# Biases put into PSUM by ScalarE instead of multiplied in by TensorE, in an adaptive-LayerNorm block

## The diff under test

ScalarE now copies a bias tile into b_k, b_q, b_y and b_f before each pair, and all products are added to what is there. One matmul at the start opens each bank. The bias rows, their halves and the selector matrices are gone; the row of b_f is loaded with the other rows of a batch. ScalarE writes h (scale and shift applied) whole in float32 and copies its high half; GpSimd subtracts for the low half, where VectorE did it before. q stays whole in float32, as does M, and their product is one float32 matmul. y's residual stays a product of h's halves with the identity. y is no longer normalised by ScalarE: VectorE subtracts the mean and multiplies by the gain, then multiplies by the root and adds x and shift. The orders and lags of the slots of all engines are changed too.

```diff
 # ScalarE
+            def make_h(at):
+                act.wait_ge(S["xt_psum"], p + 1)
+                ...
+                for cc in range(DC):
+                    last = a.activation(h[:, r % 2, cc], b_tr[:, cc * TOK:(cc + 1) * TOK], ACT.Identity,
+                                        bias=cs[:, kb, C_SA + cc:C_SA + cc + 1], scale=cs[:, kb, C_CA + cc:C_CA + cc + 1])
             def h_high(at):
-                for cc in range(DC):
-                    last = a.activation(h_hi[:, r % RING, cc], b_tr[:, cc * TOK:(cc + 1) * TOK], ACT.Copy,
-                                        scale=ca[:, (r // PPB) % 2, cc:cc + 1])
+                a.activation(h_hi[:, r % RING], h[:, r % 2], ACT.Copy).then_inc(S["hi_ready"], 1)
+            def seed_k(at):
+                if reused(p, 1):
+                    act.wait_ge(S["k_ready"], p)
+                ...
+                a.activation(b_k[:].rearrange("p (t d) -> p t d", t=PAIR),
+                             k_bias[:].unsqueeze(1).to_broadcast([P, PAIR, D]), ACT.Copy).then_inc(S["k_seeded"], 1)
+            def seed_q(at):   # waits for q_ready, copies q_bias into b_q
+            def seed_y(at):   # waits for x1_ready, copies y_bias into b_y
+            def seed_f(at):   # waits for res_ready, copies the batch's row B_F of bc into b_f
-            def q_high(at):
-                a.activation(q_hi[:, r % 4].rearrange("p c t -> p (c t)"), q_t[:, r % 2], ACT.Copy
-            def normalised_y(at):
-                act.wait_ge(S["shift_ready"], p + C_Y + 1)
-                y = [y_bank(p)[:, t * D:(t + 1) * D] for t in range(PAIR)]
-                normalised(y, y, N_Y, r + C_Y).then_inc(S["z_ready"], 1)
-            def select_a(at):
-                a.activation(sel_a[:, bb], selector(b), ACT.Copy)
 # GpSimd
+            def h_low(at):
+                pool.wait_ge(S["hi_ready"], p + 1)
+                g.tensor_tensor(h_lo[:, r % RING], h[:, r % 2], h_hi[:, r % RING].bitcast(F32), ALU.subtract
-            def q_low(at):
 # TensorE
-            def project(dst, lhs_rhs, bias):
-                mm(dst, *bias, start=True, stop=False)
+            def add_to(dst, lhs, rhs, last=False, is_transpose=False):
+                return mm(dst, lhs, rhs, start=False, stop=last, is_transpose=is_transpose, skip_group_check=True)
+            def project(dst, lhs_rhs):
                 for j, (lhs, rhs) in enumerate(lhs_rhs):
-                    last = mm(dst, lhs, rhs, start=False, stop=(j == len(lhs_rhs) - 1))
+                    ins = add_to(dst, lhs, rhs, last=(j == len(lhs_rhs) - 1))
             def project_y(at):
+                pe.wait_ge(S["y_seeded"], p + 1)
-                    mm(dst, sel_b[:, kb, 0:P], rows[:, RY:RY + D], start=True, stop=False)
                     for cc in range(DC):
-                        mm(part, h_hi[:, k, cc, tok], ident_r[:], start=False, stop=False)
-                        mm(part, h_lo[:, k, cc, tok], ident_r[:], start=False, stop=False)
+                        add_to(part, h_hi[:, k, cc, tok], ident_r[:])
+                        add_to(part, h_lo[:, k, cc, tok], ident_r[:])
                     for m in range(DC):
-                        mm(dst, q_hi[:, r % 4, m, tok], m_hi[:, kb, m], start=False, stop=False)
-                        mm(dst, q_hi[:, r % 4, m, tok], m_lo[:, kb, m], start=False, stop=False)
-                        last = mm(dst, q_lo[:, r % 4, m, tok], m_hi[:, kb, m], start=False, stop=(m == DC - 1))
+                        last = add_to(dst, q_t[:, r % 4, m, tok], m_sb[:, kb, m], last=(m == DC - 1))
             def slot(s):
-                s.pair(transpose_x, 1)
-                s.pair(project_q, 3)
-                s.per_batch(kv_product, 6)
-                s.pair(project_f, 10)
                 s.per_batch(m_product, 6)
                 s.pair(project_k, 1)
                 s.pair(accumulate_g, 2)
                 s.pair(transpose_xd, 9)
                 s.pair(project_y, 6)
+                s.pair(transpose_x, 0)
                 s.per_batch(transpose_g, 5)
+                s.pair(project_q, 2)
+                s.per_batch(kv_product, 5)
+                s.pair(project_f, 9)
 # VectorE
-            def h_low(at):
-            def m_low(at):
             def gained(at):
-                dve.wait_ge(S["z_ready"], p + 1)
-                v.tensor_tensor(yz, yz, bc[:, kb, B_GAIN:B_GAIN + 1].to_broadcast([P, PAIR, D]), ALU.mult
+                dve.wait_ge(S["y_moments"], p + 1)
+                for t in range(PAIR):
+                    yt = y_bank(p)[:, t * D:(t + 1) * D]
+                    last = v.scalar_tensor_tensor(out=yt, in0=yt, scalar=mean[:, N_Y + t:N_Y + t + 1], in1=bc[:, kb, B_GAIN],
+                                                  op0=ALU.subtract, op1=ALU.mult)
             def make_x1(at):
-                v.tensor_tensor(x1[:, r % 4].rearrange("p t d -> p (t d)"), y_bank(p)[:], xs[:, r % 2], ALU.add
+                for t in range(PAIR):
+                    last = v.scalar_tensor_tensor(out=x1[:, r % 4, t], in0=y_bank(p)[:, t * D:(t + 1) * D],
+                                                  scalar=rstd[:, (r + C_Y) % 2, N_Y + t:N_Y + t + 1],
+                                                  in1=xs[:, r % 2, t * D:(t + 1) * D], op0=ALU.mult, op1=ALU.add)
```

More of the change, by code:

```diff
@@ L57, in adaln_block @@
     SA, CA, GA, SB, CB, GB = range(NMOD)
-    RQ, RK, RV, RY, RF = (n * D for n in range(5))
-    B_GAIN, B_SHIFT, B_GB, B_CB, B_SB = range(5)
-    NBIAS = 7
+    B_GAIN, B_SHIFT, B_GB, B_CB, B_SB, B_F = range(6)
+    NBIAS = 4
     N_X, N_X1, N_Y, N_K = 0, PAIR, 2 * PAIR, 3 * PAIR
     NORMS = 3 * PAIR + PAIR * HEADS
-    BQ, BK, BV, BO, BF, GAMMA, BETA = range(NBIAS)
+    BV, BF, GAMMA, BETA = range(NBIAS)
+    C_CA, C_SA, C_SEL = 0, DC, 2 * DC
     x_pairs = x.rearrange("b (s p t) d -> (b s) p t d", p=P, t=PAIR)
@@ L82, in adaln_block @@
         xn = sb("xn", [P, 4, PAIR, D + 1])
+        h = sb("h", [P, 2, DC, TOK])
         h_hi = sb("h_hi", [P, RING, DC, TOK], F32R)
         h_lo = sb("h_lo", [P, RING, DC, TOK], F32R)
-        q_t = sb("q_t", [P, 2, DC * TOK])
-        q_hi = sb("q_hi", [P, 4, DC, TOK], F32R)
-        q_lo = sb("q_lo", [P, 4, DC, TOK], F32R)
+        q_t = sb("q_t", [P, 4, DC, TOK])
         eq = sb("eq", [P, DC * TOK])
@@ L129, in adaln_block @@
         scale = sb("scale", [P, 2, PAIR * NBLK])
[L131 to L134, removed]
+        cs = sb("cs", [P, 2, 2 * DC + 1])
+        bc = sb("bc", [P, 2, 6, D])
+        k_bias = sb("k_bias", [P, D])
+        y_bias = sb("y_bias", [P, D])
+        q_bias = sb("q_bias", [P, DC, TOK])
+        bq_t = sb("bq_t", [P, DC])
         w_gb = sb("w_gb", [P, DC, D])
@@ L143, in adaln_block @@
         kv_t = sb("kv_t", [P, DC, P])
-        m_hi = sb("m_hi", [P, 2, DC, D], F32R)
-        m_lo = sb("m_lo", [P, 2, DC, D], F32R)
+        m_sb = sb("m_sb", [P, 2, DC, D])
         ident = sb("ident", [P, P])
@@ L161, in adaln_block @@
         w_inv = sb("w_inv", [P, DC * NBLK])
-        silu_t = sb("silu_t", [P, DC, ROWS])
-        sa_t = sb("sa_t", [P, DC, ROWS])
+        silu_t = sb("silu_t", [P, DC, BATCH])
+        sa_t = sb("sa_t", [P, DC, BATCH])
         c_t = sb("c_t", [P, 3, DC * BATCH])
[L165 to L170, removed]
+        cs_t = sb("cs_t", [P, BATCH, 2 * DC + 1])
+        v_bias = sb("v_bias", [P, D])
+        gate = sb("gate", [BATCH, 3, 2 * D])
+        bc_src = sb("bc_src", [BATCH, 6, D])
+        bc_dram = nc.dram_tensor("bc_rows", (BATCH, 6 * D), F32, kind="Internal").ap()
         def bank(name):
@@ L287, in _ @@
             sp.dma_start(xin[:, 0], x_pairs[0]).then_inc(x_loaded[0], 16)
-            for n, r in ((BQ, bq), (BK, bk)):
-                sp.dma_start(bias_in[:, n], r.rearrange("(a d) -> a d", a=1).to_broadcast([ROWS, D])
-                             ).then_inc(loaded["qk_biases"], 16)
+            for tile, r in ((k_bias, bk), (y_bias, bo)):
+                sp.dma_start(tile[:], r.rearrange("(a d) -> a d", a=1).to_broadcast([P, D])
+                             ).then_inc(loaded["tiles"], 16)
+            sp.dma_start(bq_t[:], bq.rearrange("(m p) -> p m", p=P), allow_slow_non_contiguous=True
+                         ).then_inc(loaded["tiles"], 16)
             sp.dma_start(wf[:], w_ffn.rearrange("(c p) n -> p c n", p=P)).then_inc(loaded["wf"], 16)
@@ L380, in _, with bias_tiles @@
             t_, r_, c_, e_ = wtmp
+            def bias_tiles():
+                pool.wait_ge(loaded["tiles"], 16 * 3)
+                pool.wait_ge(setup["constants"], 3)
+                done(g.tensor_tensor(k_bias[:], k_bias[:], q_bias[:, 0], ALU.add))
+                g.tensor_tensor(q_bias[:], q_bias[:], bq_t[:].unsqueeze(2).to_broadcast([P, DC, TOK]), ALU.add
+                                ).then_inc(setup["bias_tiles"], 1)
             def dequantise_weight():
@@ L456, in first_slot @@
             def first_slot(s):
[L457 to L465, removed]
-            def slot(s):
[L468 to L475, removed]
```

(240 more changed lines are left out.)

386 lines of the change are left out of this document (121 added, 265 removed).

## The computation

```python
# x: (8, 1024, 256), c: (8, 256), wmod: (256, 6*256)
mod = (silu(c) @ wmod).reshape(8, 6, 1, 256)
sa, ca, ga, sb, cb, gb = (mod[:, i] for i in range(6))
ga, gb = (sign(g) * maximum(abs(g), 0.25) for g in (ga, gb))    # cut: sign(0) is +1
h = layernorm(x) * (1 + ca) + sa
# attention of h, 16 heads of 16, without a softmax
q = elu(h @ Wq + bq) + 1
k = elu(h @ Wk + bk) + 1
k = k / sqrt(sum(k * k, per head) + 1e-6)
y = h + ((q @ k.T) @ (h @ Wv + bv)) @ Wo + bo
x = x + ga * (layernorm(y) * gamma + beta)
h = layernorm(x) * (1 + cb) + sb
# feed-forward: h and the weight are rounded to a 6-bit grid in blocks of 32, each with its scale
x = x + gb * (quantised(h) @ quantised(weight).T + bias)
```

## Baseline

| | before |
|---|---|
| median of 3 runs | 415.56 us (415.2 to 416.16) |
| the profiled execution, its own time | 415.86 us |
| span in the profile | 414.1 us |
| TensorE matmul busy | 377.6 us (91%), 2798 instructions |
| VectorE busy | 354.9 us (86%) |
| ScalarE busy | 260.5 us (63%) |
| GpSimd busy | 261.1 us (63%) |
| mean granted TensorE clock | 0.979 |

### Profiler output for the unedited kernel

One profiled execution on the slowest core, in us unless ns is written; L12 is line 12 of the kernel. 1 busy time (PEld: TensorE's weight loads), 2 busy tenths in 40 slices (PEclk: granted clock), 3 DMA queues, 4 the chain that ended last, 5 costly groups with the idle time before them and its releaser, 6 DMA issues. The chain is left out here.

```text
span 414.1 us, 8886 instructions
## 1 busy us (share of the span) xinstructions
PE 377.6 (91%) x2798; PEld 353.4 (85%) x2798; DVE 354.9 (86%) x1058; ACT 260.5 (63%) x576; POOL 261.1 (63%) x234
## 2 busy tenths in 40 slices
PE   3987999999999999999999989999999998976664
PEld 3467799899999999999999979999999988975553
DVE  2799868998999899989998979989998988689962
ACT  3456756885787777766776657766776646634420
POOL 6012374585787578768686667748784887688551
PEclk9999999999999999999999999999999999989868
DMA  8700200011111311141113110131114001110011
GB/s 229 281 2 1 67 27 28 4 66 49 51 52 52 115 53 52 51 116 52 53 53 113 54 54 11 47 107 51 51 51 138 27 26 49 42 52 25 28 51 51
DMA packets 12603, 25.70 MB, mean 62 GB/s; under 512 B 1390, under 2 KB 2763, under 8 KB 12564
## 3 DMA queue, kind: packets, MB, share of 16 engines
q1 hardware_dynamic: 11316, 23.99, 17.8%
q10 hardware_dynamic: 1088, 1.05, 0.8%
q0 software_dynamic: 160, 0.21, 0.2%
HBM read 16.81 MB, written 8.43 MB: 61 GB/s over the span
## 5 line engine op out<-in xcount | busy, mean ns | idle before, releaser
L395 POOL TENSOR_TENSOR kn<-kk,rstd 128x512 f32<-128x512 f32 x32 | 34.2, 1068 | 65.9 <-DVE rstd L1149 65.9
L421 POOL TENSOR_TENSOR late<-late,bc 128x512 f32<-128x512 f32 x32 | 41.2, 1289 | 46.5 <-ACT late L531 46.1
L828 PE MATMUL b_g<-xn,kn 128*128 128x257 f32 x256 | 62.1, 385 | 1.1 <-POOL kn L395 1.1
L828 PEld LDWEIGHTS b_g<-xn,kn 128*128 128x128 f32 x256 | 46.1, 189 | 7.4 <-POOL kn L395 1.8
L436 POOL TENSOR_TENSOR late<-t,scale 128x512 f32<-128x512 fp8e4 x32 | 33.6, 1049 | 21.8 <-DVE t L1261 20.1
L531 ACT ACTIVATE b_y<-b_y,shift,rstd 128x256 f32<-128x256 f32 x58 | 28.8, 534 | 24.2 <-DVE shift L1156 23.8
L428 POOL TENSOR_TENSOR late<-late,bc 128x512 f32<-128x512 f32 x32 | 41.3, 1292 | 2.5
L403 POOL TENSOR_TENSOR q_lo<-q_t,q_hi 128x512 fp32r<-128x512 f32 x32 | 41.3, 1290 | 0.0
L414 POOL TENSOR_TENSOR late<-xin,bc 128x512 f32<-128x512 f32 x32 | 41.0, 1283 | 0.0
L560 ACT ACTIVATE h_hi<-b_tr,ca 128x256 fp32r<-128x256 f32 x64 | 26.9, 472 | 22.4 <-PE b_tr L797 22.4
L785 PE MATMUL b_f<-wg_hi,xd_lo 128*128 128x256 f32 x128 | 37.9, 296 | 0.0
(11 more groups left out here) (193 smaller groups left out, 1373.7 us busy)
## 6 DMA issues: line engine op xcount, KB each, us to landing
xin<-in_L_attn_x_dram SPq DMA_DIRECT2D x32, 256.0 KB, 2.9
out_dram<-late SPq DMA_DIRECT2D x32, 256.0 KB, 2.9
bc<-bc_rows SPq DMA_DIRECT2D x8, 640.0 KB, 5.1
late<-in_L_wmod_dram SPq DMA_DIRECT2D x1, 1024.0 KB, 10.6
late<-in_L_wmod_dram SPq DMA_DIRECT2D x1, 512.0 KB, 4.9
w_in<-in_L_attn_Wk_dram ACTq DMA_DIRECT2D x1, 256.0 KB, 2.8
w_in<-in_L_attn_Wq_dram ACTq DMA_DIRECT2D x1, 256.0 KB, 5.2
wf<-in_L_ffn_weight_dram SPq DMA_DIRECT2D x1, 256.0 KB, 7.9
```

What stands on the lines that cost most here:

```text
L395: g.tensor_tensor(kn[:, r % 2].rearrange("p t (h i) -> p (t h) i", i=HD), kk[:, r % 2].rearrange("p (h i) -> p h i", i=HD), rstd[:, (r + C ...
L421: g.tensor_tensor(pair(h2a), pair(xn2), row(B_CB, r), ALU.mult).then_inc(S["h2a_ready"], 1)
L828: last = mm(b_g[m][:, 0:D + 1], kn[:, r % 2, t, m * P:(m + 1) * P], xn[:, r % 4, t], start=(r % PPB == 0 and t == 0), stop=(r % PPB == PPB ...
```

## A guess before measuring

TensorE was taken to bound the steady part; its saving, limited by three other engines, left 9.95 us per pair, 0.9 saved. Over some 28 pairs that is 25 us: 415.6 - 25 = 390.6 us, predicted 390, between 376 and 408.

## Measured

Change in run time: +0.67%.

The changed kernel takes 418.22 us (415.85 to 423.54, median of 20 runs), the kernel before 415.75 us in the same runs (414.0 to 416.9). The ratio is 1.0067, 95% interval 1.0044 to 1.009: slower by 0.7%, where 390 us was forecast. The ratio is that of the mean times, without the two slowest runs of the changed kernel (422.35 and 423.54 us).

A forecast was written before the change was run, and what follows sets the result against it.

The forecast's parts named there:

- the saving of TensorE: TensorE's work per pair in the steady part was to fall by 1.44 us, from 10.86 to about 9.4 us.
- a change of type: On TensorE, one more change of type within y's product was to give back about 0.1 us per pair.
- The 0.96: On TensorE, eight bias products per pair at 0.12 us each were to go, saving 0.96 us.
- The 0.58: In y's product on TensorE, twelve products of halves were to become four in float32: 1.44 - 0.86 = 0.58 us saved.
- The count of 86 matmuls per pair: Matmuls the program was said to issue per pair: 80, and 24 per batch of four pairs; gave 10.86 us per pair.
- VectorE's work: VectorE per pair: loses 0.95 and about 0.17 us, gains 0.52 for y; from 10.05 to about 9.45 us.
- The pace left to the other engines: In the steady part, three engines at 9.1 to 9.45 us wait through single PSUM banks: 9.95 us per pair.
- The end: The kernel's head and tail were taken as chains of waits that stay as they are.
- The way to the other side that was named: Ring holding y's bank from fill to sum, with ScalarE's late fill: 11.2 us, kernel about 426 us; slower had 0.11.

## Review

### Why the prediction was wrong

**What came.** The forecast was 390 us, 6% faster. The changed kernel takes 418.22 us, 0.7% slower than the 415.75 of the kernel before (ratio 1.0067, interval 1.0044 to 1.009).

**The main cause: the saving of TensorE was mis-sized.** The forecast took 1.44 us of TensorE's work off each pair: 0.96 for eight bias products, 0.58 for y's product in float32 instead of three products of halves, less 0.1 for a change of type. The 0.96 was right for the q and the feed-forward product, which became 0.22 and 0.25 us shorter for two bias products each; the k product became only 0.06 shorter. The 0.58 had the wrong sign. It rested on a row that showed eight float32 instructions for G in 1.73 us, read as eight matmuls of 0.216 us. The program issues only four matmuls there: each float32 matmul is two instructions in the trace, 0.43 us together against 0.12 for a float32r one, 3.6 times as much. The Trainium skill, in "FP8 and Floating Point Precision", section TensorE Precision Notes, states that true float32 takes 4 passes through the array; the 3.6 times of the trace roughly agree. So the four products of q and M, forecast at 0.86 us, cost 1.73, and on TensorE three products of halves (0.36 us) are cheaper than one whole product (0.43). The count of 86 matmuls per pair, which the forecast took for the program's, was the trace's as well; the program before the change issues 76 and 14 per batch, 79.5 per pair. The counts show the same: y has 232 instructions for 29 pairs in the changed kernel and 116 once q and M are float32r. In the kernel before, with q and M whole as the only change, the y block grew from 2.63 to 2.94 us and the kernel from 414.42 to 421.8 us (ratio 1.0183). In the changed kernel, the same product in one float32r pass, which leaves the low halves out, brought it to 398.6 us (ratio to before 0.9604). With y's two bias products gone, y's block still takes 2.70 us after the change, against 2.63 before it.

**What was left of the saving went into waits.** From before to changed, TensorE's blocks of a slot changed by -0.22 (q), -0.25 (feed-forward, by its instructions alone), -0.06 (k), +0.08 (G) and +0.07 us (y), together -0.38. But a slot without a batch's extra work takes 10.16 us in the changed kernel (200.08 to 210.24 us) and 10.13 in the kernel before. The difference is a wait of about 0.4 us in front of the k product: its last operand, h's low half, now comes by three steps, h written by ScalarE (1.02 us), its high half copied (0.63) and the subtraction on GpSimd (1.28), 2.9 us of work, where it came by ScalarE's 0.84 us and VectorE's 0.87, 1.7 us. So the steady part gained 0.1 us per pair (10.96 against 11.06). Giving the subtraction back to VectorE, 0.69 us long there, took this wait away and brought nothing (419.72 us): the same number of slots then waited for the normalised k instead. The wait was not alone on its path: taking it away only uncovered the next.

**VectorE's work was mis-sized by half.** The forecast had VectorE lose 0.60 us per pair; it lost 0.29 (354.9 to 345.6 us over 32 pairs). The operations for y cost about as assumed (489 and 477 ns, 476 assumed). The 16-element scale operation, which the forecast passed over, went from 307 to 675 ns, 0.37 us per pair, about the part that is missing. In the timeline of the changed kernel it starts at 203.30 us and ends at 203.80, and GpSimd's subtraction for h's low half runs from 202.48 to 203.77; in the next slot it ends at 214.09, the subtraction at 214.05. Of the 32 scale operations 24 start while that subtraction runs and take 499 to 894 ns; the other eight take 164 to 176 ns. In the kernel before, 12 of 32 start beside another subtraction of GpSimd (277 to 900 ns) and 20 take 164 to 176 ns. With the subtraction for h off GpSimd the mean is 173 ns. The Trainium skill, "SBUF — State Buffer", section SBUF: two separate sides, states that GpSimd and a VectorE instruction in a two-port mode contend for one shared pair of ports: whichever starts first holds it for its whole instruction, and the other is blocked meanwhile. The ends that meet within 0.04 us agree with it; in which mode the scale operation ran, the trace does not show.

**The pace left to the other engines was taken too fast.** The forecast saw three engines at 9.1 to 9.45 us and allowed 9.95 us per pair. ScalarE was right (37.1 us more over 32 pairs, 1.16 each, forecast 1.25). But even with y in one pass, which is cheaper on TensorE than the forecast had it (four products at 0.12 us, forecast at 0.216), a pair took 10.44 us, with VectorE busy 94.76 of 100 us, and the kernel 398.6 us. So even if the float32 product had cost what the forecast took for it, 390 us would most likely not have been reached. At its right price TensorE's saving was to be 0.96 less 0.29 less 0.1, about 0.6 us per pair instead of 1.44; its blocks became 0.38 us shorter.

**The end did not stay.** The forecast left the end alone; it grew by 4.1 us (pair 21 to 32: 92.1 to 96.2), more than the steady part gained, and that is why the change measures slower and not the same. In the end's slots TensorE's transposes of the feed-forward's input now stand ahead of y's product; in the kernel before they stood behind it. They wait for GpSimd (15.7 us in six waits behind 350 us); y's product waits behind them and then takes 4.31 us for 16 instructions in a stretch whose mean granted clock is 0.84. With the two swapped the stretch has a clock of 1.00, the block takes 2.86 us, and the kernel 415.14 us, ratio to before 1.0002 (0.9973 to 1.003). That one swap removes the measured loss, although in the profiled executions it gives back only 2.3 of the 4.1 us of the end.

**The way to the other side that was named did not come about.** It was a ring through y's bank and ScalarE's late fill, at 11.2 us per pair. TensorE waited for y's fill once between 100 and 300 us, for 1.5 us. Its other waits there, 4.9 us in 14 slots, were for h's low half.

**What stays open.** What the bias fills alone bring, with h, q and y made as in the kernel before, was not run, so the 0.96 us is read from the blocks of TensorE and not from a time of the kernel. Whether a better place for q's halves would let the split pay in the changed kernel: at the places tried it took 432.85 us, although y's block was 0.3 us shorter; TensorE then waited 6.4 us for M's low half and 6.6 us for h's between 100 and 300 us. Only the whole set of changed orders was run, the swap in the end apart, so what the new orders do in the steady part is not separated from the rest.

### What to carry to other kernels

Match the instruction counts of the trace with the matmuls of the program before a time per instruction is used as a price: a float32 matmul stood here as two instructions and cost 3.6 float32r ones, so three products of halves (0.36 us) beat it (0.43 us) on TensorE. Whether the kernel gains by them depends on the engines that make the halves: the kernel before lost 7.4 us without them, and the changed kernel lost some 15 us with them at the places tried. Work taken from the fullest engine pays only if the operand that ends its next wait does not come later; behind a subtraction moved to GpSimd TensorE waited about 0.4 us in most slots, and a small VectorE operation was held up besides. And look at the order of the last slots by itself: an engine that waits in line there is slow twice, by the wait and by the lower clock after it.

### What the runs showed of the hardware that was not expected

- A 16-element operation of VectorE took 164 to 176 ns when no GpSimd operation was running at its start, and 499 to 894 ns when GpSimd's 1.28 us subtraction for h's low half was; the two then ended within 0.04 us of each other.
- The distance from one TensorE instruction to the next was 0.12 us for a float32r matmul of 256 columns; a float32 one stood as two instructions 0.216 us apart, 0.43 us in all.
- The same 16 instructions of TensorE took 2.86 us in a stretch at the full granted clock and 4.31 us in the end of the changed kernel, where TensorE had waited up to 3.4 us before its transposes. The two levels of the clock are 1.2 and 2.4 GHz; the 0.84 from 370 to 390 us is a mean over both.
